# A fused residual and norm kernel: row statistics split between VectorE and ScalarE, more products in parts, new engine orders

### Which function is being tuned?

```python
x = _layernorm(x + _L0_gnn_ref(x, adj, W_lang, W_grav, W_V, W_O, gate, log_sigma))
x = _layernorm(x + _L1_gnn_ref(x, wq1, wk1, adj, bm1))
x = _layernorm(x + _L2_gnn_ref(x, wq2, wk2, adj, bm2))
x = _layernorm(x + _L3_gnn_ref(x, adj, adj, bias))
# _L1 and _L2
scores = q[:, None, :] + k[:, :, None]          # q = wq . x, k = wk . x
att = softmax(leaky_relu(scores, 0.01), axis=-1)
agg = einsum('bcn,bmn->bcm', x, att)
out = relu(einsum('oc,bcm->bom', wm, agg) + bm[None, :, None])
# _L3
out = einsum('bnf,nm->bmf', x, support * kernel) + bias
# _layernorm
(x - mean) / sqrt(var + 1e-5)
```

### What does the change do?

- The relu-and-residual operation (STA) and the bias sum of the last layer (L3) also add up the row (`accum_out`); VectorE then only scales the sum to the negative mean. `bn_stats` and `bn_aggr` go from these 12 stages (the first layer's, KV, keep them).
- ScalarE squares x minus mean with an accumulated sum, then takes logarithm and exponential.
- The residual is read where it lies; the biased row copies of ScalarE (stage XB) are gone.
- All y are in parts, and the L3 products of pair 0; so XS stages come for pair 1 and for pair 0 before L3, and the split of the matrix of L3 (A2).
- All engines' orders are new.

```diff
+SUMMED_BY_ACT = {'L3', 'STA'}
-X_PARTS = {(0, 0, 0), (0, 0, 1), (0, 1, 0), (0, 1, 1)}
-L3_PARTS = frozenset()
+X_PARTS = {(1, 0, 1), (1, 1, 0), (0, 1, 0), (0, 0, 0), (1, 0, 0), (0, 0, 1), (1, 1, 1), (0, 1, 1)}
+L3_PARTS = {(0, 1), (0, 0)}
 # ORDERS["PE"], its end
-    QK.0.1.0 U.1.0.1.0 QT.0.1.0 QK.0.1.1 U.1.0.1.1 DEN.1.0.1 QT.0.1.1 U.0.1.0.0 DEN.0.1.0 U.0.1.0.1 YA.1.1.0
-    YA.1.1.1 YB.1.1.0 YB.1.1.1 QK.1.1.0 U.0.1.1.0 QT.1.1.0 QK.1.1.1 U.0.1.1.1 DEN.0.1.1 U.1.1.0.0 QT.1.1.1 DEN.1.1.0
-    U.1.1.0.1 L3.0.0 U.1.1.1.0 DEN.1.1.1 U.1.1.1.1 L3.1.0 L3.0.1 L3.1.1
+    YB.0.1.1 U.1.0.1.0 QT.0.1.0 QK.0.1.1 U.1.0.1.1 DEN.1.0.1 QT.0.1.1 U.0.1.0.0 DEN.0.1.0 U.0.1.0.1 YA.1.1.0
+    YB.1.1.0 U.0.1.1.0 QK.1.1.0 YA.1.1.1 YB.1.1.1 QT.1.1.0 QK.1.1.1 U.0.1.1.1 DEN.0.1.1 U.1.1.0.0 QT.1.1.1 L3.0.0
+    DEN.1.1.0 U.1.1.0.1 U.1.1.1.0 DEN.1.1.1 U.1.1.1.1 L3.1.0 L3.0.1 L3.1.1
 # ORDERS["POOL"], its end
-    V.1.1 V.1.2 DS.0.0.0 V.1.3 DS.0.0.1 XS.0.1.0 DS.1.0.0 XS.0.1.1 DS.1.0.1 DS.0.1.0 DS.0.1.1 DS.1.1.0 DS.1.1.1
+    V.1.1 V.1.2 V.1.3 DS.0.0.0 XS.1.0.0 DS.0.0.1 XS.1.0.1 XS.0.1.0 DS.1.0.0 XS.0.1.1 DS.1.0.1 DS.0.1.0 XS.1.1.0
+    XS.1.1.1 DS.0.1.1 XS.0.2.0 DS.1.1.0 DS.1.1.1 XS.0.2.1
 # ScalarE, rstd_of
+                if key[0] in SUMMED_BY_ACT:
+                    act.wait_ge(neg_mean_known[s].sem, neg_mean_known[s].after(pair, key))
+                    x = x1[pair] if key[0] == "KV" else x2[pair] if key[0] == "L3" else x_after(pair, key[1])
+                    for j in range(NT):
+                        ins = nc.scalar.activation(squares[:, j, :], x[:, NT * h + j, :], ACT.Square,
+                                                   bias=neg_mean[:, pair, s, h, j:j + 1], accum_out=sq_sum[:, pair, s, h, j:j + 1])
+                    act_own.link(act, ins)
+                    act_own.link(act, nc.scalar.activation(log_var[:, pair, s, h, :], sq_sum[:, pair, s, h, :], ACT.Ln,
+                                                           bias=eps_col[:, 0:1], scale=1.0 / D))
+                    nc.scalar.activation(rstd[:, pair, s, h, :], log_var[:, pair, s, h, :], ACT.Exp, scale=-0.5).then_inc(rstd_known[s].sem, 1)
+                    return
-            def bias_residual(pair, layer, h):
...
 # VectorE
+            def minus_mean(pair, s, h):
+                nc.vector.tensor_scalar(neg_mean[:, pair, s, h, :], row_sum[:, pair, s, h, :], -1.0 / D, None,
+                                        mult).then_inc(neg_mean_known[s].sem, 1)
 # sta
-                    dve.wait_ge(x_biased.sem, x_biased.after(pair, ("XB", layer, h), j + 1))
+                    if j:
+                        s, stage = ((0, ("KVN", h)), (1, ("NRM", 0, h)))[layer]
+                        dve.wait_ge(normed_1[s].sem, normed_1[s].after(pair, stage))
                     dve.wait_ge(b.free, b.read(pair, ("U", layer, h, 1)))
-                    nc.vector.scalar_tensor_tensor(t, u[att_set(pair, h)][:, j, :], neg_bm[:, layer, j:j + 1], t, vmax, add).then_inc(added.sem, 1)
-                for j in range(NT):
-                    dve.wait_ge(added.sem, added.after(pair, ("STA", layer, h), j + 1))
-                    ins = nc.vector.bn_stats(stats[:, pair, 1, h, j, :], x_after(pair, layer)[:, NT * h + j, :])
...
+                    nc.vector.scalar_tensor_tensor(t, u[att_set(pair, h)][:, j, :], neg_bm[:, layer, j:j + 1],
+                                                   x_of(pair, layer)[:, NT * h + j, :], vmax, add,
+                                                   accum_out=row_sum[:, pair, 1, h, j:j + 1]).then_inc(added.sem, 1)
+                dve.wait_ge(added.sem, added.after(pair, ("STA", layer, h)))
+                minus_mean(pair, 1, h)
 # l3
-                    nc.vector.tensor_tensor(t, b.t[:], bias_bc[:], add).then_inc(b.free, 1)
+                    nc.vector.scalar_tensor_tensor(t, b.t[:], 1.0, bias_bc[:], mult, add,
+                                                   accum_out=row_sum[:, pair, 1, h, mt:mt + 1]).then_inc(b.free, 1)
                     dve.wait_ge(b.free, b.read(pair, ("L3", h)))
-                    ins = nc.vector.bn_stats(stats[:, pair, 1, h, mt, :], t)
...
+                minus_mean(pair, 1, h)
```

More of the change, by code:

```diff
@@ L24 @@
     "PE": """
-    ZL.0.0 WO.0.0 ZL.0.1 ZL.0.2 ZL.0.3 GL.0.0 ZG.0.0 LT.0.0 ZG.0.1 V.0.0 V.0.1 V.0.2 WO.0.1 V.0.3 ZG.0.2 ZG.0.3
+    ZL.0.0 WO.0.0 ZL.0.1 GL.0.0 ZL.0.2 ZL.0.3 ZG.0.0 LT.0.0 ZG.0.1 V.0.0 V.0.1 WO.0.1 V.0.2 V.0.3 ZG.0.2 ZG.0.3
     GL.0.1 GG.0.0 LT.0.1 RB.0.0 RB.0.1 HB.0.0 GG.0.1 ZL.1.0 ZL.1.1 HB.0.1 ZL.1.2 ZL.1.3 GL.1.0 KT.0.0 GL.1.1 LT.1.0
-    KT.0.1 ZG.1.0 ZG.1.1 LT.1.1 RB.1.0 KV.0.0 ZG.1.2 ZG.1.3 WO.0.2 GG.1.0 GG.1.1 KV.0.1 YA.0.0.0 HB.1.1 YB.0.0.0
-    RB.1.1 HB.1.0 V.1.0 V.1.1 QK.0.0.0 V.1.2 QT.0.0.0 V.1.3 KT.1.0 YA.0.0.1 KT.1.1 YB.0.0.1 KV.1.0 U.0.0.0.0
@@ L29 @@
-    QK.0.0.1 WO.0.3 KV.1.1 QT.0.0.1 DEN.0.0.0 U.0.0.0.1 YA.1.0.0 YA.1.0.1 YB.1.0.0 YB.1.0.1 QK.1.0.0 U.0.0.1.0
-    QT.1.0.0 U.0.0.1.1 DEN.0.0.1 QK.1.0.1 U.1.0.0.0 QT.1.0.1 YA.0.1.0 YB.0.1.0 DEN.1.0.0 U.1.0.0.1 YA.0.1.1 YB.0.1.1
-    QK.0.1.0 U.1.0.1.0 QT.0.1.0 QK.0.1.1 U.1.0.1.1 DEN.1.0.1 QT.0.1.1 U.0.1.0.0 DEN.0.1.0 U.0.1.0.1 YA.1.1.0
-    YA.1.1.1 YB.1.1.0 YB.1.1.1 QK.1.1.0 U.0.1.1.0 QT.1.1.0 QK.1.1.1 U.0.1.1.1 DEN.0.1.1 U.1.1.0.0 QT.1.1.1 DEN.1.1.0
-    U.1.1.0.1 L3.0.0 U.1.1.1.0 DEN.1.1.1 U.1.1.1.1 L3.1.0 L3.0.1 L3.1.1
+    KT.0.1 ZG.1.0 ZG.1.1 LT.1.1 RB.1.0 KV.0.0 ZG.1.2 ZG.1.3 GG.1.0 GG.1.1 WO.0.2 KV.0.1 YA.0.0.0 HB.1.1 RB.1.1
@@ new lines @@
+    YB.0.0.0 HB.1.0 V.1.0 V.1.1 QK.0.0.0 V.1.2 QT.0.0.0 V.1.3 KT.1.0 YA.0.0.1 YB.0.0.1 KV.1.0 KT.1.1 QK.0.0.1
+    U.0.0.0.0 KV.1.1 QT.0.0.1 DEN.0.0.0 WO.0.3 U.0.0.0.1 YA.1.0.0 YB.1.0.0 U.0.0.1.0 QK.1.0.0 U.0.0.1.1 QT.1.0.0
+    DEN.0.0.1 YA.1.0.1 YB.1.0.1 YA.0.1.0 YB.0.1.0 QK.1.0.1 U.1.0.0.0 QK.0.1.0 QT.1.0.1 DEN.1.0.0 U.1.0.0.1 YA.0.1.1
+    YB.0.1.1 U.1.0.1.0 QT.0.1.0 QK.0.1.1 U.1.0.1.1 DEN.1.0.1 QT.0.1.1 U.0.1.0.0 DEN.0.1.0 U.0.1.0.1 YA.1.1.0
+    YB.1.1.0 U.0.1.1.0 QK.1.1.0 YA.1.1.1 YB.1.1.1 QT.1.1.0 QK.1.1.1 U.0.1.1.1 DEN.0.1.1 U.1.1.0.0 QT.1.1.1 L3.0.0
@@ L45 @@
-    NRM.1.0.1 YA.1.1.0 YA.1.1.1 YB.1.1.0 YB.1.1.1 DH.0.1.1 STA.0.1.0 QK.1.1.0 TB.1.1.0 QK.1.1.1 XB.1.1.1 NRM.0.1.0
-    DEN.0.1.1 DH.1.1.0 XB.0.1.1 DEN.1.1.0 TB.1.1.1 STA.0.1.1 NRM.0.1.1 XB.1.1.0 DH.1.1.1 DEN.1.1.1 L3.0.0 STA.1.1.0
-    NRM.1.1.0 L3N.0.0 STA.1.1.1 NRM.1.1.1 L3.1.0 L3N.1.0 L3.0.1 L3N.0.1 L3.1.1 L3N.1.1
+    XT.0.0 WL.0.0 WL.0.1 XT.0.1 WL.0.2 XT.0.2 XT.0.3 WL.0.3 WS.0.0 WS.0.1 WS.0.2 ZL.0.0 ZL.0.1 WS.0.3 WG.0.0 ZL.0.2
+    WG.0.1 WG.0.2 ZL.0.3 WG.0.3 WO.0.0 WO.0.1 SM.0.0 WO.0.2 WO.0.3 GE.0.0 ZG.0.0 ZG.0.1 V.0.0 V.0.1 V.0.2 V.0.3
@@ new lines @@
+    XT.1.0 XT.1.1 ZG.0.2 GE.0.1 ZG.0.3 GL.0.1 GL.0.0 GG.0.0 XT.1.2 XT.1.3 GG.0.1 ZL.1.0 ZL.1.1 A2.0.0 HE.0.0 HE.0.1
+    ZL.1.2 ZL.1.3 GE.1.0 KT.0.0 KT.0.1 GL.1.0 ZG.1.0 GE.1.1 ZG.1.1 KV.0.0 ZG.1.2 ZG.1.3 KVN.0.0 XS.0.0.0 GL.1.1
+    GG.1.1 GG.1.0 YA.0.0.0 KV.0.1 YB.0.0.0 HE.1.1 HE.1.0 V.1.0 KVN.0.1 QK.0.0.0 V.1.1 XS.0.0.1 TB.0.0.0 V.1.2 KT.1.0
+    YA.0.0.1 YB.0.0.1 V.1.3 KT.1.1 DH.0.0.0 KV.1.0 QK.0.0.1 KVN.1.0 XS.1.0.0 DEN.0.0.0 TB.0.0.1 KV.1.1 KVN.1.1
+    XS.1.0.1 YA.1.0.0 YB.1.0.0 STA.0.0.0 NRM.0.0.0 DH.0.0.1 QK.1.0.0 XS.0.1.0 TB.1.0.0 DEN.0.0.1 YA.1.0.1 YB.1.0.1
@@ new lines @@
+    YA.0.1.0 STA.0.0.1 NRM.0.0.1 YB.0.1.0 DH.1.0.0 QK.1.0.1 XS.0.1.1 TB.1.0.1 DEN.1.0.0 YA.0.1.1 YB.0.1.1 QK.0.1.0
+    DH.1.0.1 TB.0.1.0 QK.0.1.1 STA.1.0.0 NRM.1.0.0 DEN.1.0.1 DH.0.1.0 TB.0.1.1 XS.1.1.0 DEN.0.1.0 STA.1.0.1 YA.1.1.0
+    NRM.1.0.1 YB.1.1.0 XS.1.1.1 STA.0.1.0 NRM.0.1.0 QK.1.1.0 YA.1.1.1 XS.0.2.0 YB.1.1.1 DH.0.1.1 TB.1.1.0 DEN.0.1.1
+    QK.1.1.1 TB.1.1.1 DH.1.1.0 DEN.1.1.0 STA.0.1.1 L3.0.0 DH.1.1.1 STA.1.1.0 DEN.1.1.1 NRM.1.1.0 NRM.0.1.1 L3N.0.0
+    XS.0.2.1 STA.1.1.1 NRM.1.1.1 L3.1.0 L3.0.1 L3N.1.0 L3N.0.1 L3.1.1 L3N.1.1
@@ L48 @@
     """,
     "DVE": """
[L50 to L59, removed]
@@ L60 @@
-    L3.0.0 DL.1.1.1 STA.1.1.0 L3N.0.0 NRM.1.1.0 RES.1.1.1 STA.1.1.1 L3.1.0 NRM.1.1.1 L3.0.1 L3N.1.0 L3N.0.1 L3.1.1
-    L3N.1.1
+    WL.0.0 WL.0.1 WL.0.2 WL.0.3 WS.0.0 WS.0.1 WS.0.2 ZL.0.0 WG.0.0 WG.0.1 WS.0.3 ZL.0.1 ZL.0.2 ZL.0.3 WO.0.0 WG.0.2
+    WO.0.1 WG.0.3 WO.0.2 SM.0.0 WO.0.3 SM.0.1 ZG.0.0 ZG.0.1 V.0.0 V.0.1 V.0.2 GL.0.0 LT.0.0 V.0.3 ZG.0.2 GL.0.1
+    GG.0.0 ZG.0.3 LT.0.1 RB.0.0 RB.0.1 HB.0.0 GG.0.1 ZL.1.0 ZL.1.1 HB.0.1 EG.0.0 ZL.1.2 ZL.1.3 EG.0.1 KT.0.0 KT.0.1
+    GL.1.0 ZG.1.0 LT.1.0 GL.1.1 LT.1.1 RB.1.0 ZG.1.1 KV.0.0 ZG.1.2 ZG.1.3 KVN.0.0 GG.1.1 GG.1.0 KV.0.1 HB.1.1 RB.1.1
@@ new lines @@
+    QM.0.0.0 HB.1.0 EG.1.1 KVN.0.1 QK.0.0.0 EG.1.0 KT.1.0 AV.0.0.0.0 AV.0.0.0.1 QM.0.0.1 KV.1.0 KT.1.1 QK.0.0.1
+    DL.0.0.0 KVN.1.0 A2.0.0 KV.1.1 KVN.1.1 AV.0.0.1.0 RES.0.0.0 STA.0.0.0 AV.0.0.1.1 QM.1.0.0 QK.1.0.0 NRM.0.0.0
+    DL.0.0.1 AV.1.0.0.0 RES.0.0.1 STA.0.0.1 QM.1.0.1 AV.1.0.0.1 QK.1.0.1 QM.0.1.0 NRM.0.0.1 DL.1.0.0 QK.0.1.0
+    AV.1.0.1.0 AV.1.0.1.1 RES.1.0.0 QM.0.1.1 STA.1.0.0 DL.1.0.1 QK.0.1.1 AV.0.1.0.0 AV.0.1.0.1 NRM.1.0.0 RES.1.0.1
+    DL.0.1.0 STA.1.0.1 RES.0.1.0 NRM.1.0.1 AV.0.1.1.0 STA.0.1.0 AV.0.1.1.1 QM.1.1.0 QK.1.1.0 NRM.0.1.0 QM.1.1.1
@@ L62 @@
```

(38 more changed lines are left out.)

### Where does the old version spend its time?

The page is one execution under the profiler, slowest core; times in us unless marked ns, Lnnn a source line. Parts: engine busy times, 40 slices in busy tenths (PEclk is TensorE's granted clock), DMA queues, the critical chain, the costliest instruction groups (busy, mean ns, idle before and its releaser), DMA issues.

```text
span 234.8 us, 3272 instructions; the slowest of 8 cores (232.3 to 234.8 us)
## 1 busy us (share of the span) xinstructions
PE 222.0 (95%) x1106; PEld 165.5 (70%) x1106; DVE 166.5 (71%) x413; ACT 119.7 (51%) x264; POOL 66.7 (28%) x52
## 2 busy tenths in 40 slices
PE   7799999999899999999999999999999999999960
PEld 6487899889799999998796675475654854544320
DVE  0242986222867758668858797797998687999992
ACT  2555752221626230746862856657666557827342
POOL 0473400001700000120397006745660606050000
PEclk9999999999999999999999999999999999999995
DMA  5996390000000000000034000000000000001127
GB/s 95 368 304 213 43 328 6 3 0 0 6 0 0 0 3 3 0 1 0 3 61 163 0 0 4 0 0 1 0 0 3 1 0 0 0 0 49 45 53 216
DMA packets 6609, 11.56 MB, mean 49 GB/s; under 512 B 1216, under 2 KB 1856, under 8 KB 6592
## 3 DMA queue, kind: packets, MB, share of 16 engines
q1 hardware_dynamic: 6592, 11.35, 16.1%
HBM read 9.25 MB, written 2.10 MB: 48 GB/s over the span
## 4 chain that ended last, share of the span: by engine, by line
PE 69%; DVE 12%; issue 7%; POOL 5%; DMA 3%; ACT 3%; POOLq 1%; SPq 0%; DVEq 0%; ACTq 0%
PE bank_p L451 27%; PE bank_u L675 7%; PE bank_p L649 6%; PE bank_g L451 5%; DMA att<-in_w_l 3%; PE bank_g L675 3%; PE bank_g L459 3%; PE bank_g L458 3%; PE bank_u L451 2%; DVE att L1120 2%; DVE stats L1145 2%; PE bank_g L592 1%; PE bank_y L636 1%; POOL den_sum L1196 1%; POOL den_sum L1194 1%
## 5 line engine op out<-in xcount | busy, mean ns | idle before, releaser
L675 PE MATMUL bank_g<-att,y_out_late 128*128 128x512 f32 x64 | 28.8, 593 | 0.0
L675 PE MATMUL bank_u<-att,y_out 128*128 128x512 f32 x64 | 28.8, 593 | 0.0
L1221 POOL TENSOR_TENSOR x_l<-x,x_h 128x512 fp32r<-128x512 f32 x8 | 10.9, 1379 | 44.2 <-ACT x_h L894 44.2
L1120 DVE TENSOR_SCALAR att<-k_exp,ab 128x512 f32<-128x512 f32 x32 | 22.8, 769 | 0.5 <-issue 0.2
L1194 POOL TENSOR_TENSOR den_sum<-att 128x512 f32<-128x512 f32 x8 | 11.1, 1392 | 37.9 <-DVE att L1120 37.9
L675 PEld LDWEIGHTS bank_g<-att,y_out_late 128*128 128x128 f32 x64 | 11.9, 190 | 12.4 <-issue 11.5
L675 PEld LDWEIGHTS bank_u<-att,y_out 128*128 128x128 f32 x64 | 11.8, 190 | 11.7 <-issue 11.5
L451 PE MATMUL bank_p<-xt_h,wg_h 128*128 128x256 f32 x64 | 18.3, 285 | 0.0
L451 PE MATMUL bank_p<-xt_h,wg_l 128*128 128x256 f32 x64 | 18.2, 284 | 0.0
L451 PE MATMUL bank_p<-xt_l,wg_h 128*128 128x256 f32 x64 | 18.2, 284 | 0.0
L993 DVE SCALAR_TENSOR_TENSOR z_l<-z_h,bank_p 128x512 fp32r<-128x512 f32 x14 | 9.5, 684 | 12.2 <-ACT z_h L782 12.1
(11 more groups left out here) (213 smaller groups left out, 605.4 us busy)
## 6 DMA issues: line engine op xcount, KB each, us to landing
xt_in<-in_xt SPq DMA_DIRECT2D x4, 256.0 KB, 7.1
att<-in_w_l SPq DMA_DIRECT2D x4, 256.0 KB, 8.1
x<-in_w_o SPq DMA_DIRECT2D x4, 256.0 KB, 6.2
x<-in_w_v SPq DMA_DIRECT2D x4, 256.0 KB, 8.5
wg_stage<-in_w_g SPq DMA_DIRECT2D x4, 256.0 KB, 9.4
x<-in_xn SPq DMA_DIRECT2D x2, 512.0 KB, 6.1
x_late<-in_xn SPq DMA_DIRECT2D x2, 512.0 KB, 6.0
out<-x SPq DMA_DIRECT2D x4, 256.0 KB, 3.0
```

Source lines behind the costliest of these rows:

```text
L675: mm = pe.matmul(b.t[:], y_out[pair][:, h, i, y_cols(layer, ot)], att[n][:, i, :], start=i == 0, stop=i == KD - 1)
L1120: nc.vector.tensor_scalar(att[n][:, i, :], k_exp[n][:], ab[:, pair, h, 0, i:i + 1], ab[:, pair, h, 1, i:i + 1], mult, vmax).then_inc(att_v ...
L1221: nc.gpsimd.tensor_tensor(x_l[pair][:, t, :], x_of(pair, layer)[:, t, :], f32(x_h[pair][:, t, :]), ALU.subtract).then_inc(x_lo.sem, 1)
```

### How long did it take before?

| | |
|---|---|
| median of 3 runs | 238.45 us |
| the profiled execution, its time | 236.55 us |
| its span on the slowest core (others 232.3 to 234.5) | 234.8 us |
| TensorE busy | 222.0 us (95%) |
| VectorE busy | 166.5 us (71%) |
| ScalarE busy | 119.7 us (51%) |
| GpSimd busy | 66.7 us (28%) |
| VectorE, bn_stats of 128 x 512 | 680 ns |
| VectorE, bn_aggr | 163 ns |
| VectorE, relu and residual of 128 x 512 (line 1142) | 744 ns |
| ScalarE, biased copy of 128 x 512 (line 912) | 709 ns |
| ScalarE, exponential of 128 x 512 in SBUF (line 883) | 630 ns |
| ScalarE, high part of 128 x 1024 (line 894) | 1052 ns |
| GpSimd, low rest of 128 x 512 (line 1221) | 1379 ns |

### What was predicted before the run?

TensorE was taken to set the time, VectorE close behind. Gains of 3.0 us from parts and 1.0 at the end, less 0.3 for splits, made 3.7 us: 238.45 to 234.75, taken as 234.7 us; range 232.5 to 238.0.

### Did it help?

The kernel now needs 0.64% less time.

The changed kernel takes 237.23 us, the median of its runs, against 238.56 us for the kernel before: ratio 0.9936, 95% interval 0.992 to 0.9952. In a second comparison, later, the ratio was 0.9979, interval 0.9951 to 1.0006 (medians 237.28 against 237.59 us). So it is faster by 1.3 us by the first pair of medians and by 0.3 us by the second, whose interval reaches just past 1, and not by 3.7. The profiled execution took 237.07 us with a span of 235.3 us on its slowest core.

What follows compares the result with a forecast made beforehand.

Steps and rivals of the forecast that it cites:

- VectorE and TensorE bound the stretch: From 200 to 215 us: TensorE sets the time, busy 15.00 of 15.00 us, VectorE close behind with 14.62.
- Parts save 3.0 us of TensorE: Four y of pair 1 and two L3 products of pair 0: 0.5 us less each, 3.0 us, all on the path.
- The splits cost 0.3 us in all: Six new splits between normalisation and low product: 1.05 us of ScalarE, 2 x 1.38 of GpSimd; 0.3 us allowed in all.
- Each of 12 stages frees 1.7 us of VectorE: Row sums: each stage drops two bn_stats of 0.68 us and two aggregates of 0.16; mostly beside TensorE, paying nothing directly.
- Squares of 0.63 us: Row statistics: ScalarE takes two squares of about 0.63 us in each of the 12 stages.
- The end gains 1.0 us: Behind the last matmuls: last sum starts near 226.7 us, logarithm comes near 228.95, 1.0 us sooner against the matmuls.
- The other side: GpSimd delays low products or sums about 1.3 us in five of six stages; about 241 us; chance of slower 0.12.

### Why was the prediction wrong?

The forecast was 234.7 us, 3.7 us less. The time fell by 1.3 us (238.56 to 237.23), in the right direction, and by 0.3 us in a second comparison, whose interval reaches just past 1. The causes of the measured outcome, outright: TensorE had 2.5 us less work, but new waits of 2.3 us, 0.6 us of old ones being gone, left only 0.8 us of it; and the end, which was to become 1.0 us shorter, became longer, as ScalarE's squares and then the late start of the stores bound it. What keeps the kernel ahead at all is the products in parts: with them whole again it took 238.93 us, 1.0061 times the old kernel's time (237.59 us beside it).

- *VectorE and TensorE bound the stretch.* Right: from 200 to 215 us TensorE had been busy 15.00 us of 15. The change gave VectorE its slack there (14.62 to 11.71 us of 15), but ScalarE rose from 8.84 to 10.55 and, from 222 to 229 us, from 3.21 to 6.48 of 7 us.
- *Parts save 3.0 us of TensorE, all of it on the path as long as TensorE stays full.* This step failed. The saving of work was somewhat over-sized: from pair 0's first y on, TensorE's stretch less its waits fell by 2.5 us. But TensorE did not stay full. It waited four times at a y of pair 1, 2.3 us that are new, so that from its first product to its last matmul the eight cores fell from 217.16 to 216.39 us on average, 0.77 us, all of it behind pair 0's first y (123.18 to 122.39 us). With the products of pair 1 and L3 whole again this last stretch was 123.67 us, so the parts give 1.3 us: 1.2 us of the new waits were theirs. The other 1.0 us of waits stayed and came with the new orders and statistics, which by themselves lengthen the stretch by 0.5 us.
- *The splits cost 0.3 us in all, since the orders have other work there.* This term was mis-sized: the waits that it stood for grew by 1.7 us (2.3 new, 0.6 gone). ScalarE works in order, and its copies out of TensorE's banks stood behind operations that wait for VectorE, and behind the new split x_h of 1.06 us. Two swaps in ScalarE's order alone shortened TensorE's stretch by 0.65 us, to 215.74; one wait of 0.66 us went.
- *Each of 12 stages frees 1.7 us of VectorE.* That would be 20 us; 11.4 were freed. The sums' 24 accumulator reads of 0.08 us, the twelve scalings to the negative mean (3.0 us in all, where twelve of 0.15 us stood before) and the rest of the new split matrix (0.7 us) were in no term, and VectorE was held up more beside GpSimd: in the changed kernel the negative mean of two columns took 0.17 us alone and 1.11 us when GpSimd was at work, the k factors of four columns 0.23 and 1.36 us, a normalisation 0.54 and 1.55 us. The Trainium skill, SBUF — State Buffer, section "Who interferes with whom", says that VectorE in a two-port mode contends with GpSimd for a shared pair of ports, as does a VectorE instruction with two SBUF inputs with a GpSimd instruction that reads SBUF, and that in a two-port mode the one that issues first has the pair for its whole instruction while the other is blocked. The traces agree that the held operations end as GpSimd's does or just behind it (the k factors at 188.81 + 1.36 against 188.86 + 1.29 us, the normalisation at 190.22 + 1.55 against 190.23 + 1.26 us); which of the two came first cannot be read from starts that are at most 0.05 us apart.
- *Squares of 0.63 us.* They took 0.71 us each, and an accumulator read of 0.19 us behind each overlaps it, 0.72 us from start to start.
- *The end gains 1.0 us.* This step failed too. The last sum started at 226.55 us, near the forecast 226.7, but from the last matmul to the last logarithm it took 3.46 us instead of 3.29. ScalarE had two halves to square and two to normalise in 7 us, and did them in order. With bn_stats back in the last layer that stretch was 2.40 us. So an earlier last sum did give 0.9 us (3.29 to 2.40), and the squares on ScalarE took 1.06 us back.
- *What no term of the sum held: the stores.* The new order of VectorE puts the last sums ahead of a half whose tiles stand first in the store queue. The last six tiles, 1.5 MB, went out from 1.5 us after the last matmul on instead of 0.35. The span ended 3.99 us behind the last normalisation instead of 3.26. With one half normalised and stored sooner it ended 3.24 us behind it and the kernel took 236.13 us. With bn_stats in the last layer the burst began 3.0 us after the last matmul, the span ended 7.56 us behind the last normalisation, and the kernel took 240.11 us although its compute ended sooner.
- *The other side*, waits on GpSimd of 1.3 us each in five stages, did not come: the new waits were for ScalarE and VectorE, and GpSimd acted through VectorE.

For the mean core these pieces sum to -0.77 + 0.17 + 0.73 = +0.13 us between one trace of each kernel, while the measured medians fell by 0.3 and 1.3 us. The trace of the old kernel is of its good case: that execution took 236.55 us against a median of 238.45, and its mean core span was 233.7 us, where all runs of the old kernel in the second comparison give 234.65. The rows that the forecast was read from were those of this good case. In the second comparison the changed kernel's mean core span was 234.41 us, 0.24 less, and its slowest core's 0.39 less (235.56 against 235.95 us, means of the runs). So about 0.2 us of that gain is the mean core's, and the rest a smaller excess of the slowest core over it.

The time is that of the slowest core, and some cores of the old kernel run late. Of its core spans 7 of 136 in the second comparison, and 26 of 128 in a later set, were 236 us or more; of the changed kernel's it was 1 of 72 beside the former and 0 of 24 in the first comparison, too few to call the difference shown. One trace of the old kernel (with only its store queue swapped) shows such cores: 219.3 to 220.0 us of TensorE's stretch on three of them and 217.1 to 217.6 on five, parting where VectorE and GpSimd meet (0.88 and 1.60 us on a core that goes well, 1.99 and 1.28 us on one that does not). The changed form was within 216.1 and 216.7 us on all 24 cores of three traces. That such cores make up the difference between 0.3 and 1.3 us is not shown, and whether statistics or orders bear on them was not separated.

Why six tiles in one burst took so long with bn_stats in the last layer (8.6 us from the first of these stores to the end of the span, against 7.6 in the changed kernel, where the last two tiles were ready later) is open. The Trainium skill, HBM Reference, section "Specifications (TRN2)", says that two cores of a pair share a memory's bandwidth and get about 358 GB/s each; the changed kernel's burst reached 365 GB/s in a window of 1 us on one core, the bn_stats kernel's moved between 109 and 322 GB/s from 230 to 236 us on another, and no run here separates the cores' shares.

### What carries over to other kernels?

Work moved off a full engine is gained only where the engine that takes it over has room at that place; look at its in-order queue, and above all for copies that free the first engine's buffers standing behind the new work. Before a tail of computation is shortened, find when the first of the last stores can start and how many wait in line behind it: order normalisations and store queue by what is ready first. Where the time is that of the slowest of several cores, read all cores of the trace, and more than one execution: where two engines' operations meet nearly at once, cores can fall on either side.

### What did the runs show of the hardware?

- Which of VectorE and GpSimd is held where they meet decides a microsecond: the same instructions took 0.88 and 1.60 us on one core, 1.99 and 1.28 us on another. Even operations of two or four columns are held: 0.17 to 1.11 us, 0.23 to 1.36 us.
- A late start of the stores is dear: with six tiles in one burst on all cores the end came 7.56 us behind the last normalisation, with two tiles ahead, two in the middle and two at the end 3.24 us.
- A y in parts (24 products of 258 columns) takes about 3.0 us and whole (16 instructions) 3.5 us on a full TensorE, and fills a bank every 0.72 us instead of every 0.87 us. Where the copy out of a bank came late, TensorE waited: 0.54 us at 150 us in the changed kernel, at a place where the whole y had no wait.
